# Queries and keys kept on chip in every attention layer: two parity-masked key copies in place of eight masked ones and of a DRAM round trip

## The chip, the cores and the metric

The kernel runs on all 8 cores of one Trainium2 chip. Each core takes 4 of the 32 batch elements (b = 0 to 3), holds all weights itself and exchanges nothing with the others. The metric is the device time in microseconds of the slowest core.

## The reference, cut to what matters

For each batch element x is 128 tokens by 256 features. Four blocks follow one another:

```python
x = x + tanh(g_x[0]) * cross(ln(x), ctx)     # 16 heads of 16: q = x Wq + bq, k = ctx Wk + bk, v; softmax(q k / 4) v; Wo, bo
x = x + tanh(g_f[0]) * ragged(ln(x))         # 8 heads of 32; 4 slices of tokens see 256, 128, 64, 32 features; own layernorm, biases
x = x + tanh(g_x[1]) * (ln(x) * decayed_sum(ctx * ctx))
x = x + tanh(g_f[1]) * relative(ln(x))       # 16 heads of 16, softmax((q k + shift(q p)) / 4) v, no biases; then mixture of experts
# experts: x2 = ln(src); top 4 of 32 experts by sigmoid; h = relu(x2 keys[e]); out = sum over e of gate * (h values[e])
```

`p` are projected sinusoids of 255 relative positions. `shift` picks, for query i and key j, the product of q[i] with position i - j.

## The kernel before, in words

Work is cut into 12 steps n: four batch elements of the cross layer, four of the ragged, four of the relative. A step has units u of four heads: 4 units in the cross and the relative layer, 2 in the ragged. A list scheduler, `timetable()`, runs while the program is built. It knows every stage with its inputs, an assumed duration and an urgency, and writes out one fixed order of stages for each of the five engines; semaphores keep the dependences. The whole order can therefore shift when a stage or its assumed cost is changed.

The stages of one step, with their lines:

- `norm` and `rstd` on VectorE and GpSimd normalise x; `input_T` (L702) transposes it on TensorE and ScalarE copies it out.
- `qk` (L708) projects keys, then queries, in f32 into the two halves of PSUM bank 3, 16 records for 8 matmuls. `high` on ScalarE writes the f16 high part (L943 with the bias for cross and ragged, L939 without for relative). `low` on VectorE writes the f16 remainder (L1135, L1130) and frees the bank. Both go to `parts` (printed `qk_parts`), in 3 slots.
- Cross and ragged: a head has 16 or 32 features, so a matmul over all 128 rows would mix heads. `mask` (L1152, VectorE) therefore writes a copy of keys, high and low, for each head of the 128 rows, zero outside that head: 8 multiplies of 128x512 for each cross step (two parts of four), 4 for each ragged step. The copies lie in tiles that are free then: `rel_shifted` and `qk_stack` for cross, the last experts' slices of `keys_hi` and `keys_lo` for ragged. `scores` (L786) is three matmuls of 512 columns over 128 rows: high x high, high x low, low x high.
- Relative: `store` (L562, L565, SyncE) writes the parts to DRAM in three transfers, `load` (L574) reads them back stacked, so that one 64-row slice holds a head's 16 features four times, high and low beside each other. `rel` (L769) multiplies a half unit's two heads with the stacked positions: two matmuls of 256 columns into bank 6; it waits until the last half unit was copied out. `rel_copy` (L954, ScalarE) copies the bank to `rel_rows`, of which there are two; SyncE stores it to DRAM (L579) and loads it back shifted (L589). `scores` (L782) is four matmuls of 128 columns over 64 rows. The positions themselves are stacked through DRAM once (L594, L600).
- `max` (L1167; L1164 for relative) and `exp` (L965; L963), `transpose` (L795), `copy_pT` (L1173 or L972), `values` (L806), which is four matmuls into four 32-column groups of the array, then `inverse`, `heads` (L1185), `out` (L821) and `update`.

Beside it, 16 chunks of expert weights are loaded on SyncE and split into high and low parts by GpSimd and ScalarE (L651, L999, L658).

The experts run over two groups of two batch elements, 16 pairs of experts each. `hidden` (L868) is 12 and `outputs` (L889) 12 matmuls of 256 columns for each pair, with `hid_high` (L1019), `hid_low` (L1231) and `added` (L1244) behind them. The first group needs the relative layer of b = 0 and 1 only; the attention of b = 2 and 3 is interleaved with it.

## Time and profile before

| what | value |
|---|---|
| median of 3 runs | 315.93 us (313.36 to 316.17) |
| profiled execution | 313.25 us, span of its slowest core 311.5 us |
| busy: PE, weight loads, DVE, ACT, POOL | 248.2, 180.1, 230.8, 152.4, 108.1 us |
| moved by DMA | 33.18 MB |
| spans of the 8 cores | 303.6 to 311.5 us |

PE is TensorE, DVE VectorE, ACT ScalarE, POOL GpSimd, SP SyncE. A busy time is a sum over instructions of one engine, overlap counted once; PE matmuls are pipelined and their ends modelled. The granted clock is TensorE's, 1.00 standing for 2.4 GHz and 0.50 for 1.2 GHz.

### The profile page before, as it was taken

The page shows a single profiled execution, that of the slowest core. Times are in us where ns is not written, and L with a number is a line of the kernel's source. Part 1 is how long each engine was busy: PE and PEld are TensorE (multiplying, and loading weights), DVE is VectorE, ACT ScalarE, POOL GpSimd, SP SyncE. Part 2 cuts the span into 40 slices and gives each one's busy share as a digit, 9 for nine tenths or more (in the row PEclk, how much of TensorE's full clock was granted, in tenths as well). Part 3 has the DMA queues.
Part 4 walks back from the last instruction along what each step waited for, and adds up shares of the span by engine and source line. Part 5 has one row for each costly group of instructions (what it writes and reads, how often), then busy time and mean ns, then how long its engine had stood idle before and what let it go on. Part 6 is the DMA issues. An engine that isn't in the chain of part 4 may idle for free.

```text
span 311.5 us, 5888 instructions; the slowest of 8 cores (303.6 to 311.5 us)
## 1 busy us (share of the span) xinstructions
PE 248.2 (80%) x1824; PEld 180.1 (58%) x1824; DVE 230.8 (74%) x710; ACT 152.4 (49%) x543; POOL 108.1 (35%) x155
## 2 busy tenths in 40 slices
PE   0674699695795747957788957799999999999994
PEld 0663466364563425733536533467767877888883
DVE  1677949997899988474632677446879999988886
ACT  2226559587557365433576783742347613222220
POOL 3239502588677678765652042100000011000000
PEclk9988979999979955885756795559999999999999
DMA  4997000275622041486887866430054000100000
GB/s 139 261 345 238 3 0 2 64 141 113 158 67 69 22 115 39 114 254 201 227 231 209 249 179 192 137 102 0 2 170 137 3 2 0 35 0 3 2 0 34
DMA packets 42781, 33.18 MB, mean 107 GB/s; under 512 B 2432, under 2 KB 41600, under 8 KB 42624
## 3 DMA queue, kind: packets, MB, share of 16 engines
q1 hardware_dynamic: 42320, 32.74, 37.4%
q8 instruction: 15, 0.25, 0.3%
q10 hardware_dynamic: 432, 0.08, 0.1%
q14 instruction: 14, 0.11, 0.1%
HBM read 21.28 MB, written 11.53 MB: 105 GB/s over the span
## 4 chain that ended last, share of the span: by engine, by line
PE 43%; DVE 24%; DMA 11%; issue 9%; ACT 8%; SPq 2%; POOL 1%; DVEq 0%; ACTq 0%
PE bank L868 13%; PE bank L889 11%; PE bank L708 5%; DMA shape_constants<-in_fixed 4%; DVE qk_stack L1152 3%; DVE neg_max L1167 3%; PE bank L795 3%; PE bank L821 2%; DVE t L1244 2%; ACT probs L965 2%; PE bank L769 2%; DMA rel_scratch<-rel_rows 2%; DMA qk_stack<-qk_scratch 2%; ACT probs L963 2%; DMA rel_shifted<-rel_scratch 2%
## 5 line engine op out<-in xcount | busy, mean ns | idle before, releaser
L1244 DVE SCALAR_TENSOR_TENSOR t<-bank,gate,t 128x256 f32<-128x256 f32 x124 | 53.0, 476 | 5.5 <-PE bank L889 5.3
L889 PE MATMUL bank<-vals_hi,ctxT 128*128 128x256 f16 x256 | 49.7, 277 | 1.0 <-DVE t L1244 0.5
L1019 ACT ACTIVATE ctxT<-bank 128x512 f16<-128x512 f32 x32 | 19.1, 597 | 57.8 <-PE bank L889 36.4
L965 ACT ACTIVATE probs<-bank,neg_max 128x128 f32<-128x128 f32 x96 | 33.9, 368 | 23.4 <-DVE neg_max L1167 20.3
L628 POOL TENSOR_TENSOR var<-mean_var,eps 128x1 f32<-128x1 f32 x28 | 6.8, 241 | 97.9 <-DVE mean_var L1058 97.4
L889 PE MATMUL bank<-vals_lo,ctxT 128*128 128x256 f16 x128 | 35.4, 276 | 0.0
L795 PE MATMUL bank<-shape_constants,probs 128*128 128x128 f32 x160 | 29.7, 317 | 3.0 <-ACT probs L963 2.7
L954 ACT ACTIVATE rel_rows<-bank 128x512 f32<-128x512 f32 x32 | 18.9, 592 | 23.2 <-PE bank L769 22.4
L1231 DVE SCALAR_TENSOR_TENSOR ctxT<-bank,ctxT 128x512 f16<-128x512 f32 x32 | 21.9, 684 | 10.2 <-ACT ctxT L1019 10.1
L889 PEld LDWEIGHTS bank<-vals_hi,ctxT 128*128 128x128 f16 x256 | 25.5, 100 | 6.5 <-issue 2.4
L795 PEld LDWEIGHTS bank<-shape_constants,probs 128*128 128x128 f32 x160 | 22.3, 164 | 10.4 <-issue 4.0
L868 PE MATMUL bank<-x2T_hi,keys_hi 128*128 128x256 f16 x128 | 25.4, 281 | 1.1 <-DVE ctxT L1231 1.1
L868 PE MATMUL bank<-x2T_hi,keys_lo 128*128 128x256 f16 x128 | 25.4, 282 | 0.0
L868 PE MATMUL bank<-x2T_lo,keys_hi 128*128 128x256 f16 x128 | 25.4, 282 | 0.0
L963 ACT ACTIVATE probs<-rel_shifted,neg_max 128x128 f32<-128x128 f32 x64 | 24.8, 392 | 1.3 <-DVE neg_max L1164 0.7
L1164 DVE CUSTOM_DVE_ANT_0 rel_shifted<-bank,rel_shifted 128x128 f32<-128x128 f32 x64 | 14.7, 286 | 12.8 <-DMA rel_shifted<-rel_scratch 12.3
L769 PE MATMUL bank<-pos_stack,qk_stack 64*128 64x256 f16 x64 | 16.0, 342 | 9.3 <-ACT rel_rows L954 6.2
L1173 DVE COPY probsT<-bank 128x512 f32<-128x512 f32 x28 | 19.0, 684 | 5.1 <-PE bank L795 4.3
L1167 DVE TENSOR_REDUCE neg_max<-bank 128x4 f32<-128x512 f32 x24 | 16.2, 681 | 5.1 <-PE bank L786 5.0
L965 ACT ACTIVATION_READ_ACCUMULATOR probs<-bank,neg_max 128x1 f32 x96 | 19.8, 206 | 0.0
L806 PE MATMUL bank<-probsT,v 128*32 128x128 f32 x320 | 17.3, 310 | 1.2 <-DVE yT L1185 0.6
L658 POOL TENSOR_TENSOR vals_lo<-vals_staged,vals_hi 128x512 f16<-128x512 f32 x12 | 14.1, 1174 | 10.9 <-ACT vals_hi L999 10.9
(146 smaller groups left out, 545.4 us busy)
## 6 DMA issues: line engine op xcount, KB each, us to landing
rel_scratch<-rel_rows SPq DMA_DIRECT2D x16, 512.0 KB, 3.5
rel_shifted<-rel_scratch SPq DMA_DIRECT2D x16, 256.0 KB, 3.8
keys_staged<-in_keys SPq DMA_DIRECT2D x24, 128.0 KB, 4.2
vals_staged<-in_values SPq DMA_DIRECT2D x12, 256.0 KB, 4.8
qk_stack<-qk_scratch SPq DMA_DIRECT2D x4, 512.0 KB, 5.5
cross_weights<-in_cross_weights SPq DMA_DIRECT2D x2, 512.0 KB, 8.8
ragged_weights<-in_ragged_weights SPq DMA_DIRECT2D x1, 1024.0 KB, 14.4
relative_weights<-in_relative_weights SPq DMA_DIRECT2D x2, 512.0 KB, 9.1
```

The source lines that it names most:

```text
L769: ins = nc.tensor.matmul(bF[:, i * RELP:(i + 1) * RELP], stack[half(p), batch(n) % STACKS, 0, r, t, :], pos[half(p), r, t, :], start=True, ...
L795: ins = nc.tensor.transpose(banks[pT_bank(k)][:, i * S:(i + 1) * S], pr[:, k % 2, i, :], m["ident"])
L868: ins = nc.tensor.matmul(banks[hidden_bank(q)][:, j * width:(j + 1) * width], keys[kp][:, k, CHUNK * c + j, :], x2p[xp][:, k, group * widt ...
L889: ins = nc.tensor.matmul(banks[bank][:, t * D:(t + 1) * D], hT[q % 2][hp][:, j * width + t * P:j * width + (t + 1) * P], vals[vp][:, e, :] ...
L954: nc.scalar.activation(relrow[:, u % 2, 2 * i:2 * i + 2, :], bF[:].rearrange("p (h r) -> p h r", h=2), ACT.Copy).then_inc(rel_copied, 1)
L963: ins = nc.scalar.activation(pr[:, k % 2, i, :], bd[:, u, i], ACT.Exp, scale=-1.0, bias=nmax[:, k % 2, i:i + 1], accum_out=sums[:, b, h:h ...
L965: ins = nc.scalar.activation(pr[:, k % 2, i, :], banks[score_bank(k)][:, i * S:(i + 1) * S], ACT.Exp, bias=nmax[:, k % 2, i:i + 1], accum_ ...
L1019: nc.scalar.activation(hT[q % 2][0], banks[hidden_bank(q)][:], ACT.Relu).then_inc(h_hi, 1)
L1167: nc.vector.tensor_reduce(nmax[:, k % 2], banks[score_bank(k)][:].rearrange("p (h s) -> p h s", h=4), AX, ALU.max, negate=True).then_inc(m ...
L1173: nc.vector.tensor_copy(prT[:, k % 2], banks[pT_bank(k)][:].rearrange("p (h s) -> p h s", h=4)).then_inc(pT_copied_dve, 1)
L1231: nc.vector.scalar_tensor_tensor(hT[q % 2][1], banks[hidden_bank(q)][:], 0.0, hT[q % 2][0], ALU.max, ALU.subtract).then_inc(h_ready, 1)
L1244: nc.vector.scalar_tensor_tensor(acc[:, b], part, own, acc[:, b], ALU.mult, ALU.add).then_inc(y_added, 1)
```

## The change

The DRAM round trip, its scratch tensors and the masked copies by head go away. Of keys there are now two copies, `own_keys`, one zero in the odd heads and one in the even (by `odd_even`, a scale of 0 or 1 for each row). They are written straight from PSUM: ScalarE the two high parts and the query's, VectorE the two low parts and the query's. All layers then compute scores over a slice of 32 rows (cross, relative: two heads, one of each parity) or 64 rows (ragged), by queries against both copies. Positions get the same two copies. Biases of queries and keys are added on TensorE: once, the bias columns are transposed (`bias_T`) and split (`bias_high`, `bias_low`), and then two 8-row matmuls for each 128x128 result add them. A unit's heads now share a row slice and a 32-column group of the output (`members`), so `values` takes two cross or relative units at once, alternating between their column groups. `probsT` has 4 buffers in place of 2, the parts 4 slots in place of 3.

```diff
-STACKS = 3
-SLOTS = 3
+SLOTS = 4
@@ timetable
+    add("pe", "bias_T", 0, 0, 100, [("scale_queries", 0, 0)])
+    add("act", "bias_high", 0, 0, 200, [("bias_T", 0, 0)])
+    add("dve", "bias_low", 0, 0, 200, [("bias_high", 0, 0)])
...
-        add("pe", "qk", n, 0, 1800, [("input_copy", n, 0), ("scale_queries", 0, 0), ("scale_wq", layer, 0)], takes=3)
+        add("pe", "qk", n, 0, 1800 if rel else 2250, [("input_copy", n, 0), ("scale_queries", 0, 0), ("scale_wq", layer, 0), ("bias_low", 0, 0)], takes=3)
...
-        for part in range((2, 1, 0)[layer]):
-            add("dve", "mask", n, part, 800, [("low", n, 0)] + ([("scores", n - 2, units(n) - 1)] if b >= 2 else []))
-            add("sp", "store", n, 0, 1950, [("low", n, 0)] + early, moves=1460, last=360)
-            add("sp", "load", n, 0, 500, [("store", n, 0), ...
...
-                    add("pe", "rel", n, h, 220, [("load", n, 0), ("pos_load", 0, 0), ("rel_copy", *half)])
+                    add("pe", "rel", n, h, 650, [("low", n, 0), ("pos_low", 0, 0), ("rel_copy", *half)])
...
-            add("pe", "scores", n, u, 240 if rel else 700, [operands] + ...
+            add("pe", "scores", n, u, 650, [("low", n, 0)] + ...
@@ members, rows
     if kind(n) == RAGGED:
-        return [(r, u, 0, 4 * u + r) for r in range(GROUPS)]
-    t, p = u // 2, u % 2
-    return [(r, t, p, 8 * t + 2 * r + p) for r in range(GROUPS)]
+        return [(2 * u + q, t, 0, 4 * t + 2 * u + q) for t in range(KT) for q in range(2)]
+    return [(u, t, p, 8 * t + 2 * u + p) for t in range(KT) for p in range(2)]
+def rows_of_unit(n, u):
+    width = P // units(n)
+    return slice(u * width, (u + 1) * width)
+def value_units(n, u):
+    return (u,) if kind(n) == RAGGED else (u - 1, u)
@@ SyncE: store_parts, load_stack, store_positions, load_positions are gone
@@ GpSimd, ahead of its first rstd
+                pool.wait_ge(ident_loaded, 16)
+                nc.gpsimd.tensor_copy(bias_rows[:], m["ident"][0:8, 0:8].unsqueeze(2).to_broadcast([8, 8, S])).then_inc(bias_rows_set, 1)
@@ TensorE
+                def bias_T():
+                    pe.wait_ge(bq_scaled, 2)
+                    pe.wait_ge(ident_loaded, 16)
+                    nc.tensor.transpose(bQK[0:8, 0:P], m["cols"][:, 0:4, :].rearrange("p i t -> p (i t)"), m["ident"]).then_inc(bias_T_done, 1)
+                def proj_biased(n, i, ps, w, src):
+                    if kind(n) == RELATIVE:
+                        return proj_T(ps, w, src)
+                    for t in range(KT):
+                        for k in range(KT):
+                            nc.tensor.matmul(ps[:, t, :], w[:, k, t * P:(t + 1) * P], src[:, k, :], start=(k == 0), stop=False)
+                        for part in range(2):
+                            ins = nc.tensor.matmul(ps[:, t, :], bias_parts[:, part], bias_rows[:, 4 * kind(n) + 2 * i + t], start=False, stop=(part == 1))
+                    return ins
...
+                terms = ((0, 0), (0, 1), (1, 0))
@@ rel_products
-                    for i, (r, t, p, head) in enumerate(members(n, h // 2)[2 * (h % 2):2 * (h % 2) + 2]):
-                        ins = nc.tensor.matmul(bF[:, i * RELP:(i + 1) * RELP], stack[half(p), batch(n) % STACKS, 0, r, t, :], pos[half(p), r, t, :], start=True, stop=True)
+                    rows = rows_of_unit(n, u)
+                    for i, (part, pos_part) in enumerate(terms):
+                        ins = nc.tensor.matmul(bF[:].rearrange("p (q r) -> p q r", q=2), queries[rows, n % SLOTS, part, t, :], pos[rows, pos_part, :, t, :], start=(i == 0), stop=(i == 2))
@@ scores
+                    for t in range(KT):
+                        for i, (part, key_part) in enumerate(terms):
+                            ins = nc.tensor.matmul(bank[:, 2 * t * S:2 * (t + 1) * S].rearrange("p (q s) -> p q s", q=2), queries[rows, n % SLOTS, part, t, :], own_keys[rows, n % SLOTS, key_part, :, t, :],
+                                                   start=(i == 0), stop=(i == 2))
@@ values
+                    done = value_units(n, u)
+                    for i in range(4):
+                        for j in done:
+                            r, t, p, h = members(n, j)[i]
+                            ins = nc.tensor.matmul(psY[32 * r:32 * r + 32, t, :], v[:, b, p, t * P + 32 * r:t * P + 32 * r + 32], prT[:, unit_index(n, j) % 4, i, :], ...
@@ ScalarE, high_parts (four 128x128, or two 128x256 for relative, before)
+                    for q in range(2):
+                        nc.scalar.activation(own_keys[:, n % SLOTS, 0, q], psK, ACT.Identity, scale=odd_even[kind(n)][:, q:q + 1])
+                    nc.scalar.activation(queries[:, n % SLOTS, 0], psQ, ACT.Copy).then_inc(qk_hi, 1)
@@ VectorE, low_parts (four 128x128, or two 128x256 for relative, before); mask_keys is gone
+                    for q in range(2):
+                        nc.vector.scalar_tensor_tensor(own_keys[:, n % SLOTS, 1, q], psK, odd_even[kind(n)][:, q:q + 1], own_keys[:, n % SLOTS, 0, q], ALU.mult, ALU.subtract)
+                    nc.vector.tensor_tensor(queries[:, n % SLOTS, 1], psQ, queries[:, n % SLOTS, 0], ALU.subtract).then_inc(qk_split, 1)
```

The wait of the last weight chunks for the ragged layer's scores (L997) falls away, as their slices hold no masked keys any more.

## Rows read from the trace of the kernel before

**Rows 1.** Stretches: busy of PE, PEld, DVE, ACT, POOL; clock, DMA share, GB/s

```profile
17.00:45.00 28.00, 19.39 (x113) 13.10 (x113) 20.62 (x46) 14.43 (x69) 14.39 (x16) 0.86 0.44 149
45.00:70.00 25.00, 21.80 (x180) 13.77 (x178) 23.22 (x62) 20.21 (x90) 12.54 (x20) 1.00 0.32 65
70.00:126.00 56.00, 38.74 (x248) 27.01 (x252) 47.98 (x123) 32.38 (x129) 41.80 (x58) 0.83 0.35 85
126.00:200.60 74.60, 56.39 (x336) 34.86 (x337) 40.16 (x178) 43.88 (x142) 32.46 (x42) 0.68 0.70 202
200.60:209.50 8.90, 8.36 (x42) 5.55 (x41) 4.43 (x22) 5.46 (x21) 0.00 (x0) 0.51 0.37 115
209.50:311.50 102.00, 96.33 (x882) 79.21 (x880) 86.53 (x245) 32.76 (x88) 1.77 (x4) 1.00 0.10 30
```

**Rows 2.** Shares of the chain that ended last, 0 to 70 us

```profile
by line: DMA shape_constants<-in_fixed 19.5%; DVE qk_stack L1152 12.9%; ACT probs L965 10.1%; issue 9.5%; DVE neg_max L1167 5.1%; PE bank L786 4.6%; DVE probsT L1173 3.7%; PE bank L795 3.6%; ACT qk_parts L943 2.9%; PE bank L735 2.6%; PE ban
```

**Rows 3.** The same, 70 to 126 us

```profile
by line: issue 21.8%; PE bank L708 14.0%; DVE neg_max L1167 9.6%; DVE qk_parts L1135 7.8%; DVE keys_lo L1152 6.1%; DVE keys_hi L1152 4.8%; DVE t L1066 4.2%; DVE aux_all L1066 3.7%; POOL rstd L630 3.0%; PE bank L786 2.6%; DVE probsT L1173 2.
```

**Rows 4.** The same, 126 to 200.6 us

```profile
by line: PE bank L708 10.0%; issue 8.9%; DMA rel_scratch<-rel_rows 8.2%; DMA qk_stack<-qk_scratch 8.1%; ACT probs L963 7.6%; DMA rel_shifted<-rel_scratch 7.4%; PE bank L769 6.6%; PE bank L821 5.5%; ACT rel_rows L954 4.7%; DMA qk_scratch<-qk
```

**Rows 5.** The masks alone (L1152) by stretch: DVE busy, count, clock, DMA

```profile
17.00:45.00 28.00, 9.31 (x16) 0.86 0.44 149
45.00:70.00 25.00, 4.74 (x8) 1.00 0.32 65
70.00:126.00 56.00, 10.37 (x16) 0.83 0.35 85
```

**Rows 6.** Low parts, groups by line and shape: busy us, mean ns of one

```profile
L1135 DVE SCALAR_TENSOR_TENSOR qk_parts<-bank,cols,qk_parts 128x128 f16<-128x128 f32 x32 | 8.9, 341 | 3.3 <-ACT qk_parts L943 3.3
L1130 DVE TENSOR_TENSOR qk_parts<-bank,qk_parts 128x256 f16<-128x256 f32 x8 | 3.0, 418 | 4.3 <-ACT qk_parts L939 4.3
```

**Rows 7.** Position products (L769) before and after the experts start: PE, PEld busy

```profile
126.00:200.60 74.60, 13.09 (x50) 3.04 (x50) 0.68 0.70 202
200.60:311.50 110.90, 2.94 (x14) 0.79 (x14) 0.96 0.12 37
```

**Rows 8.** Relative scores (L782), the same

```profile
126.00:200.60 74.60, 4.64 (x40) 3.25 (x40) 0.68 0.70 202
200.60:311.50 110.90, 2.60 (x24) 1.62 (x24) 0.96 0.12 37
```

**Rows 9.** Values (L806), after the experts start

```profile
200.60:311.50 110.90, 3.20 (x64) 1.32 (x64) 0.96 0.12 37
```

**Rows 10.** Timeline of PE, a position product between expert matmuls: start, us

```profile
224.05 0.27 PE L889 MATMUL bank<-vals_hi,ctxT 128*128 128x256 f16 x1
224.25 0.39 PE L769 MATMUL bank<-pos_stack,qk_stack 64*128 64x256 f16 x2
224.57 0.39 PE L868 MATMUL bank<-x2T_hi,keys_hi 128*128 128x256 f16 x2
```

**Rows 11.** Timeline of PE, position products beside scores

```profile
172.96 0.39 PE L769 MATMUL bank<-pos_stack,qk_stack 64*128 64x256 f16 x1
172.97 0.39 PE L782 MATMUL bank<-qk_stack 64*128 64x128 f16 x2
```

**Rows 12.** The chain at the relative layer's start and later: start, us, what

```profile
127.52 0.60 SPq L562
...
128.80 2.69 DMA qk_scratch<-qk_parts
...
131.57 6.04 DMA qk_stack<-qk_scratch
137.62 0.14 issue
...
155.73 6.10 DMA rel_scratch<-rel_rows
```

**Rows 13.** The chain in the last experts

```profile
299.92 1.31 PE bank L868 x12
```

**Rows 14.** Timeline of VectorE at the start

```profile
19.10 0.35 DVE L1048 TENSOR_SCALAR rows<-rows,tanh_gates 128x256 f32<-128x256 f32 x1 [2.02 <-DMA shape_constants<-in_fixed]
```

202 lines of the change are left out of this document (64 added, 138 removed).

## Prediction

> **What bounds the kernel now.** I read the stretches first, because the share of busy time over the whole span mixes stages with different limits. Rows 1 divide the span where the work changes: cross until 70 us, ragged until 126, the relative layer of b = 0 and 1 until 200.6, experts with the rest of attention behind that. [rows 1] Then I read the chain of work that ended last for each of these stretches, since it tells which of the busy engines was waited for.
>
> The reader is to see four limits. In 17 to 45 us no engine is full (PE 19.4, DVE 20.6 of 28 us). In 45 to 70 PE (21.8 of 25 at full clock) and DVE (23.2) are both nearly full. In 70 to 126 DVE is the limit (48.0 of 56; PE 38.7). In 126 to 200.6 none is full (PE 56.4, DVE 40.2 of 74.6), the DMA engines are at 0.70 and TensorE has a mean clock of 0.68. From 200.6 PE is full to the end: 8.4 of 8.9 us at clock 0.51, then 96.3 of 102 at 1.00. [rows 1]
>
> The chain agrees. Mask copies (L1152) are 12.9% of 70 us, 9.0 us [rows 2], and 6.1 + 4.8 = 10.9% of 56 us, 6.1 us [rows 3]: 15.1 us of chain. Between 126 and 200.6 the chain spreads over the projections, both DRAM trips and the position products. [rows 4]
>
> **The change part by part.** All is summed against the profiled execution (313.25 us, span 311.5) and then carried to the median, 315.93 us, which is 2.7 higher.
>
> *Masks.* 40 of the 48 copies run between 17 and 126 us, for 9.3 + 4.7 + 10.4 = 24.4 us of DVE. [rows 5] The other 8 lie before 17 us, where VectorE soon waits for a transfer anyway, until 19.1. [rows 14] Not all of the 24.4 us is worth time: the chain counts 15.1. Of that some 4 us lie in 45 to 70 us, where PE, at 21.8 of 25 us, comes next, so I take half of those 4. Masks give **-13**. The bounds are -6.5, if ScalarE's exponentials (10.1% of the chain up to 70 us [rows 2]) or PE step in for half of it, and -20, if the copies of 17 to 45 and 70 to 126 us (19.7 us) come off whole.
>
> *High and low parts.* VectorE did four instructions of 341 ns for a cross or ragged step, 1.36 us; now it does two fused ones and one plain one of 128x256. The plain one has a row, 418 ns; a fused one over 256 columns isn't below it, nor above two of 341. So a step costs 1.25 to 1.8 us, near the lower end since the fixed part is paid three times in place of four: no change there. [rows 6] In the relative layer two become three, on VectorE (+0.4 to 0.7) and on ScalarE alike, about 0.9 us a step; two steps lie in the chain before the experts: **+1.8**.
>
> *Biases.* The last experts do 12 matmuls of 256 columns in 1.31 us, so 109 ns each at full clock. [rows 13] Eight matmuls of 128 columns for a cross or ragged `qk` then take 8 x 0.055 = 0.44 us, if few rows are no cheaper than many; at most 0.87 at half clock. Eight steps: 3.5 us of PE. Projections (L708) are 14.0% of the chain in 70 to 126 [rows 3], three or four biased steps in all: **+1.5** (0 to 3.5). The new start chain (transpose, ScalarE, VectorE, each with one small instruction, then the first `qk`; and a copy on GpSimd ahead of the first `rstd`, with that norm queued behind it) can delay the first `qk` by 0 to 3 us. VectorE's wait until 19.1 us for the constants covers it [rows 14]; without that cover it costs its 3 us. I take 0.
>
> *Scores in cross and ragged.* Three matmuls of 512 columns become six of 256: 1536 columns before and after, as a matmul's time goes by its columns. What may be new is the change of array shape. With a position product between expert matmuls the next expert matmul starts 0.52 us after the last one; 0.11 of it is the last one's own and 0.22 two products of 256 columns. [rows 10] The remaining 0.19 us is what two changes of shape cost. 24 units of full-height scores become slices: 4.6 us of PE, a third of it on the path: **+1.5** (0 to 4.6). The Trainium skill, TensorEngine Tiling (Array Packing), Key Properties, states that changing the tiling mode drains TensorE, which speaks against this change. By that rule and the whole 4.6 on the path the sum below would be 3 us later; with no such drain 1.5 earlier. The trace agrees with the rule, at 0.19 us for a pair of changes.
>
> *Values.* Four 32-column matmuls went to four column groups; now two groups alternate. 8 units took 3.20 us, 0.40 each [rows 9]; with half as many groups this stays at 0.40 or at most doubles. The nearest row shows them overlapped, and I take a third more, +0.12 us a unit. In cross and ragged, 24 units, 3 us, a third on the path: **+1** (0 to 9.6). Batching two units makes the first wait for the second; four `probsT` buffers cover this, and the gain or loss is below 1 us either way.
>
> *Cross and ragged together:* -13 + 1.5 + 1.5 + 1 = **-9**.
>
> *Relative layer before the experts (126 to 200.6).* For b = 0 the parts are ready when SyncE issues the first store at 127.52; store 2.69 us, load 6.04 us, and the chain comes back to TensorE at 137.62. Without the trip the product can follow at once: -10.1. SyncE also loses its three issues a step (0.60 us for one) that stand ahead of a `rel_scratch` store, and that store, 6.10 us long in the chain, was in flight beside the stacks' transfers. [rows 12] All `rel_scratch` stores together are 8.2% of 74.6 us of chain, and the DMA engines stand at 0.70. [rows 1, 4] I take two issues, 1.2, and a bit over half of that one store, 3.3: -4.5 (0 to -7). What is late next is PE. A position product has 3 x 512 columns in place of 2 x 256: 1024 more, 0.43 us at full clock and 0.85 at half. L769 is 6.6% of this chain, 4.9 us or 8 products of 0.6. [rows 4] 8 x 0.43 = 3.4 to 8 x 0.85 = 6.8; at the middle, **+5.1**. The relative scores have 1536 columns in place of 512, the same 0.43 to 0.85 more, but are done while the shifted rows still travel: one in the chain, +0.6. Values +0.5, parts +1.8 (above). Together -10.1 - 4.5 + 5.1 + 0.6 + 0.5 + 1.8 = **-6.6** (-14 to +8; the upper end is rival C).
>
> *Experts.* PE is full here [rows 1], so each added column counts. 64 records of L769 in the whole are 32 products; 14 records stand here with some lost, 8 products. [rows 7] 24 records of L782 are 6 units. [rows 8] (8 + 6) x 0.43 = 6.0, and 8 units of values x 0.12 = 1.0: +7. VectorE can't take over as the limit, having 86.5 of 102 us. [rows 1] The first 8.9 us run at clock 0.51 [rows 1]; at full clock from the start they would save 4.3. PE is denser ahead of them now, so I take 1 off: **+6** (+3 to +12, where the upper end has all 16 products and 8 units here).
>
> Sum: -9 - 6.6 + 6 = -9.6. The profiled execution goes to 303.7 us, the median to **306.3 us**, -3.0%.
>
> **The rivals.** A is this forecast.
>
> B, the relief is worth more. Masks come off with -20, and PE, with more columns and fewer waits, gets full clock in the relative layer: products +3.4 there, and the experts start at full clock. For it: 45 to 70 us shows clock 1.00 with PE busy 21.8 of 25. Against it: 126 to 200.6 had PE busy three quarters of the time and yet 0.68. [rows 1] Sum: -20 + 4 - 10 + 3 = -23, **293 us**.
>
> C, slower: TensorE becomes the limit of the relative layer at its low clock. Place: 126 to 200.6. 25 products and 10 units of scores stand there [rows 7, 8], 35 x 0.43 = 15 us of added columns at full clock, 22 us at 0.68. PE was busy 56.4 [rows 1], which makes 78.5, more than the stretch has; with two fifths of the present idle time kept (7), less 3 us of overlap, the stretch goes from 74.6 to 82, +7.5. With cross and ragged at -9 and the experts at +8: +6.5, **322 us**. It decides from where this stretch takes more than 77.6 us, since then -9 and +6 are eaten. For it: products are handed on one by one through a single bank, so they can't be crowded together. Against it: idle PE time is 18 us and the wait for the stacks was over 10 of PE's worst delay.
>
> D, the masks are hidden anyway: -6.5 for them, the costs of +4, -4 and +7: 0.5, **316 us**. For it: 17 to 45 us has no full engine. Against it: 15.1 us of masks stand in the chain. [rows 2, 3]
>
> E, slices overlap. Scores of one unit and position products of another lie in different rows; if TensorE runs them at once the added columns are partly free. For it: two of the kernel's 64-row matmuls started 10 ns apart, a product and a score. [rows 11] Against it: within a unit all six share their rows, and among expert matmuls there is no partner. With 10 units of scores in the relative layer and 3 beside products later, about 13 x 0.43 = 5.6: **301 us**. The Trainium skill, TensorE: Matmul & The Clock Gate, Part 3, states the rule that matmuls in distinct row groups run concurrently; the trace agrees at that one place.
>
> That the change doesn't do what it says is no rival of its own: the wait for the stacks and all mask copies are absent from the new code. The new order written by the scheduler can move any of these by a few us.
>
> **How the numbers follow.** Chances: A 0.38, B 0.25, C 0.17, D 0.13, E 0.07. About 1% (3 us) is what a measurement of this kernel tells from no change. A, B and E are faster by more: 0.70, less a little of A's slower edge and more of D's faster edge, 0.70. D gives most of "within 1%": 0.13. Slower: 0.17. For the range, B's 293 with its bounds goes to about 288, and C counts up to 321; what is left out is the half of C above and B's far end, under 0.2. The range is 288 to 321; A's own is 299 to 312.
>
> **What would show it.** In the profile after: no L1152 and no `qk_stack`; DVE's total down by some 24 us to 207; moved bytes down by 5 MB; the first position product of b = 0 within 2 us of its low part; first expert matmul at 200.6 - 9 - 6.6 = 185 us; from there to the end 117 us in place of 110.9, PE still full; TensorE's clock in the relative stretch 0.7 to 0.85. I am wrong if the first expert matmul stands later than 195 (then C, to be seen as PE full at clock 0.5 to 0.7), if it stands before 175 (then B), or if the stretch of experts grew by over 12 us, which would mean that slices cost more than their columns.

## The result, and the profile after

The change made the kernel slower. Beside each other on one chip, five runs each, it took 346.48 us in the median (336.9 to 349.6) and the kernel before 314.14 (313.4 to 316.2); the ratio is 1.078, with a 95% interval of 1.064 to 1.092. The prediction was 306.3 us, range 288 to 321. The profiled execution took 340.78 us, with a span of 338.9 on its slowest core (core 4), against 313.25 and 311.5 before. Medians here and below take in every execution, while ratios and the table of all cores hold undisturbed ones alone, so where the two differ the ratio is the figure to use.

The stretches come first, as for the kernel before. These rows answer to [rows 1]; the cuts follow the work (relative projections of b = 0 from 125 us, first expert matmul at 206.6).

```profile
17.00:45.00 28.00, 27.13 (x118) 18.02 (x120) 9.70 (x23) 10.69 (x50) 14.03 (x16) 1.00 0.41 124
45.00:70.00 25.00, 25.00 (x117) 16.68 (x114) 8.67 (x17) 12.56 (x63) 0.00 (x0) 1.00 0.00 1
70.00:126.00 56.00, 52.29 (x410) 38.37 (x409) 40.48 (x121) 36.25 (x143) 35.33 (x55) 0.97 0.21 57
126.00:206.60 80.60, 65.20 (x346) 39.52 (x345) 47.75 (x179) 44.89 (x149) 48.51 (x61) 0.67 0.43 125
206.60:338.90 132.30, 126.94 (x1010) 96.39 (x1010) 97.23 (x295) 48.24 (x131) 5.08 (x7) 0.94 0.17 53
```

VectorE is relieved as planned: 9.70 + 8.67 us of 53, where it had 20.62 + 23.22. Yet the relative layer starts no earlier, because TensorE is now busy for 52.13 of these 53 us, and completes only 117 records in the 25 us where it completed 180. The rows print a clock of 1.00 there. That can't be trusted, and the pitch of the matmuls shows why. Timeline of TensorE after, start and length in us: the same instructions before and after 71.6 us.

```profile
55.01 1.46 PE L760 MATMUL bank<-masked_keys,query_parts 32*128 32x256 f16 x6
56.40 1.11 PE L770 MATMUL bank<-shape_constants,probs 128*128 128x128 f32 x4
...
78.41 0.66 PE L770 MATMUL bank<-shape_constants,probs 128*128 128x128 f32 x4
79.05 0.82 PE L760 MATMUL bank<-masked_keys,query_parts 32*128 32x256 f16 x6
```

Six score matmuls take 1.46 us at 55 us (1.39 until the next starts) and 0.82 at 79; four transposes of an unchanged shape take 1.11 and 0.66. All 49 such pitches that the eight cores show before their first record of the clock are 1.39 us. So TensorE was at 1.2 GHz up to 71.6 us on this core. The trace has a record of the clock only where it changes, and the page prints 1.00 until the first one. That first record, a rise to the full clock, stands at 49 to 74 us on the eight cores after, and at 11 to 24 us before. So the row to compare with 45 to 70 us of [rows 1] is one at half clock. The Trainium skill, TensorE: Matmul & The Clock Gate, Part 1 (The HAM clock gate), says that the clock follows how busy TensorE has been lately. By the printed busy time the trace speaks against this as the whole rule: busy 25.00 of 25 us, and half clock; before, busy 21.80 of 25, and full clock. The printed time also holds what TensorE loses when the height of its operands changes (measured under "Bias height and late weights"), so this comparison alone doesn't decide it.

The chain of waits, shares by line, answers to [rows 2], [rows 3] and [rows 4]. The first row is 0 to 126 us, the second 126 to 206.6.

```profile
by line: PE bank L692 20.4%; PE bank L760 15.0%; PE bank L770 10.1%; PE bank L784 8.0%; PE bank L723 6.7%; PE bank L694 6.0%; PE bank L799 4.4%; DMA gates<-in_gates 4.1%; issue 3.9%; DVE masked_keys L1108 1.9%; PE bank L731 1.9%; PE bank L8
by line: PE bank L745 16.2%; issue 9.9%; PE bank L770 7.5%; PE bank L677 6.0%; ACT probs L935 5.7%; DVE aux_all L1044 5.1%; PE bank L799 5.0%; PE bank L723 5.0%; PE bank L760 4.6%; PE bank L784 3.7%; DVE x_all L1074 3.4%; POOL rstd L599 2.8
```

The masks (12.9% and 10.9%) and the trip of the stacks (8.1%) are gone from it, and TensorE has taken their place throughout. Next come the position products L745, relative scores L760 and values L784, each before and after the experts start; they answer to [rows 7], [rows 8] and [rows 9].

```profile
126.00:206.60 80.60, 20.70 (x48) 4.06 (x48) 0.67 0.43 125
206.60:338.90 132.30, 14.99 (x48) 3.67 (x48) 0.94 0.17 53
...
126.00:206.60 80.60, 10.95 (x60) 5.75 (x60) 0.67 0.43 125
206.60:338.90 132.30, 7.24 (x48) 4.32 (x48) 0.94 0.17 53
...
126.00:206.60 80.60, 7.52 (x96) 4.94 (x96) 0.67 0.43 125
206.60:338.90 132.30, 4.27 (x64) 3.23 (x64) 0.94 0.17 53
```

Of 32 products (96 records) 16 now lie among the experts, where 8 had been, and they take 15.0 us instead of 2.9. The scores there went from 2.6 to 7.2, the values from 3.2 to 4.3. That is 17.8 of the 21.4 us by which the experts' stretch grew, from 110.9 to 132.3, while the pace of the experts themselves is as before [rows 13]: 1.31 us for 12.

The low parts cost what was priced. These two groups answer to [rows 6]: a step is 2 x 476 + 414 ns = 1.37 us.

```profile
L1108 DVE SCALAR_TENSOR_TENSOR masked_keys<-bank,parity_of,masked_keys 128x256 f16<-128x256 f32 x24 | 10.4, 476 | 6.0 <-ACT query_parts L916 5.9
L1109 DVE TENSOR_TENSOR query_parts<-bank,query_parts 128x256 f16<-128x256 f32 x12 | 5.0, 414 | 0.0
```

Last, the expert weights. In the timeline of SyncE no chunk is issued for 80 us, since the fourth one waits for the decayed sums, which the scheduler put behind almost all of ragged. Before, that chunk was issued at 59.8 us (core 4).

```profile
23.71 0.43 SPq L542 DMA_DIRECT2D selw<-in_selw  x1
103.54 0.88 SPq L552 DMA_DIRECT2D ctx_squares<-in_keys  x2
```

The timeline of TensorE shows the first expert matmul, released by GpSimd's split of weights. The idle time just before it is 2.45 us here and on core 0, and 0.7 to 1.1 us on the other six cores.

```profile
206.61 0.59 PE L846 MATMUL bank<-x2T_hi,keys_hi 128*128 128x256 f16 x2 [2.45 <-POOL vals_lo L627]
```

And these are GpSimd's last splits (count, shortest/median/longest in ns, first and last start in us); before, the last one started at 190.2 on the same core.

```profile
L627 POOL TENSOR_TENSOR vals_lo<-ctx_squares,vals_hi x4: 1155/1182/1376, 118.5 to 219.8; 128x512 f16<-128x512 f32 x4
```

### The profile page after: what moved, and what is told of

It is laid out like the page before. It is cut to its first block, busy times and chain, and to the rows that moved or that the text cites. A ratio compares the mean times of both kernels' runs of the same rounds, so it can differ in the third digit from the quotient of the medians.

```text
span 338.9 us, 6157 instructions; the slowest of 8 cores (322.9 to 338.9 us)
## 1 busy us (share of the span) xinstructions
PE 304.9 (90%) x2025; PEld 214.3 (63%) x2025; DVE 210.7 (62%) x662; ACT 156.4 (46%) x541; POOL 109.2 (32%) x156
## 2 busy tenths in 40 slices
DMA packets 34542, 27.95 MB, mean 82 GB/s; under 512 B 2128, under 2 KB 33616, under 8 KB 34384
## 4 chain that ended last, share of the span: by engine, by line
PE 74%; DVE 12%; issue 5%; ACT 4%; POOL 2%; DMA 2%; ACTq 0%; DVEq 0%
PE bank L846 12%; PE bank L867 12%; PE bank L760 9%; PE bank L745 8%; PE bank L692 8%; PE bank L770 7%; PE bank L784 5%; PE bank L723 4%; PE bank L799 3%; PE bank L677 2%; PE bank L694 2%; DVE t L1203 2%; DMA gates<-in_gates 2%; ACT probs L935 1%; DVE aux_all L1044 1%
## 5 line engine op out<-in xcount | busy, mean ns | idle before, releaser
L1203 DVE SCALAR_TENSOR_TENSOR t<-bank,gate,t 128x256 f32<-128x256 f32 x124 | 53.4, 477 | 15.3 <-PE bank L867 10.6
L867 PE MATMUL bank<-vals_hi,ctxT 128*128 128x256 f16 x256 | 50.5, 278 | 1.2 <-DVE t L1203 0.8
L760 PE MATMUL bank<-masked_keys,query_parts 32*128 32x256 f16 (+1 forms) x240 | 41.7, 334 | 0.6 <-ACT probs L937 0.5
L745 PE MATMUL bank<-pos_parts,query_parts 32*128 32x512 f16 x96 | 35.7, 491 | 1.8 <-ACT rel_rows L926 1.4
L770 PE MATMUL bank<-shape_constants,probs 128*128 128x128 f32 x160 | 31.9, 341 | 1.5 <-ACT probs L935 1.3
L760 PEld LDWEIGHTS bank<-masked_keys,query_parts 32*128 32x128 f16 (+1 forms) x240 | 22.7, 111 | 14.6 <-issue 7.0
L770 PEld LDWEIGHTS bank<-shape_constants,probs 128*128 128x128 f32 x160 | 23.0, 174 | 11.0 <-issue 8.3
L1190 DVE SCALAR_TENSOR_TENSOR ctxT<-bank,ctxT 128x512 f16<-128x512 f32 x32 | 21.9, 683 | 11.4 <-ACT ctxT L991 11.4
L915 ACT ACTIVATE masked_keys<-bank,parity_of 128x256 f16<-128x256 f32 x24 | 10.1, 470 | 36.0 <-PE bank L694 29.6
L1129 DVE COPY probsT<-bank 128x512 f32<-128x512 f32 x28 | 19.2, 686 | 10.9 <-PE bank L770 6.7
L784 PE MATMUL bank<-probsT,v 128*32 128x128 f32 x320 | 24.0, 308 | 2.1 <-DVE probsT L1129 1.4
## 6 DMA issues: line engine op xcount, KB each, us to landing
relative_weights<-in_relative_weights SPq DMA_DIRECT2D x2, 512.0 KB, 10.7
```

The costliest lines, as they stand in the source:

```text
L745: ins = nc.tensor.matmul(bF[:].rearrange("p (q r) -> p q r", q=2), queries[rows, n % SLOTS, part, t, :], pos[rows, pos_part, :, t, :], sta ...
L760: ins = nc.tensor.matmul(bank[:, 2 * t * S:2 * (t + 1) * S].rearrange("p (q s) -> p q s", q=2), queries[rows, n % SLOTS, part, t, :], own_ ...
L770: ins = nc.tensor.transpose(banks[pT_bank(k)][:, i * S:(i + 1) * S], pr[:, k % 2, i, :], m["ident"])
L784: ins = nc.tensor.matmul(psY[32 * r:32 * r + 32, t, :], v[:, b, p, t * P + 32 * r:t * P + 32 * r + 32], prT[:, unit_index(n, j) % 4, i, :] ...
L867: ins = nc.tensor.matmul(banks[bank][:, t * D:(t + 1) * D], hT[q % 2][hp][:, j * width + t * P:j * width + (t + 1) * P], vals[vp][:, e, :] ...
L1129: nc.vector.tensor_copy(prT[:, k % 4], banks[pT_bank(k)][:].rearrange("p (h s) -> p h s", h=4)).then_inc(pT_copied_dve, 1)
```

## The experiments

Three causes stood against each other: the low height of the new matmuls (the number of rows that they read, and with it the clock), their added columns, and the new order of work. Times below are medians; each ratio is to the kernel before on the same chip, which stood at 312.7 to 313.8 us there.

### Height: four runs

**Scores of cross and ragged over 128 rows.**

```diff
-                    rows = rows_of_unit(n, u)
+                    rows = rows_of_unit(n, u) if kind(n) == RELATIVE else slice(0, P)
```

> The changed kernel with the score matmuls of the cross and the ragged layer over all 128 rows instead of 32 or 64 (so they no longer keep the heads of a slice apart; the relative layer is as it was). Same number of matmuls, same 256 columns each, same waits and order. Theory A, the height of a matmul's operands decides how soon TensorE is granted its full clock: in the changed kernel six score matmuls took 1.39 us (half clock) up to 71.6 us on cores 0 to 4 although TensorE was busy throughout; here they take 0.8 us from about 25 us on, the stretch up to the first input transpose of the relative layer gets some 15 to 20 us shorter, and the time falls from 346 to about 325 us. Theory B, the additional dependencies or the order of work or plain chance kept the clock low: no change, 340 to 348 us, the pitch of six stays 1.39 us up to about 70 us. A second rival, height costs by itself at equal clock (a slice is cheaper or dearer than a full operand): the pitch at full clock differs from 0.76 to 0.82 us.

Measured: 325.96 us, ratio 1.037 (1.030 to 1.044). The first rise of the clock stands at 26 to 38 us.

**All scores and products over 128 rows** (`rows = slice(0, P)` in `scores` and `rel_products`).

> As the run before, and the relative layer's products and scores over all 128 rows as well. Theory A: besides the gain of the first two layers, the half clock that ruled the relative layer in the changed kernel from 138 us on disappears or shortens, the stretch from the relative layer's first scores to the first expert matmul goes from 80.6 us towards 70 and the experts' stretch from 132.3 to about 125; 305 to 315 us in all. Theory B: as the changed kernel, 340 to 348 us.

Measured: 310.51 us, ratio 0.992 (0.987 to 0.996). The heads of a slice are no longer kept apart, but not one instruction was taken out, no wait and no column, and the kernel is 8% faster than the changed one. Theory B falls.

**The kernel before with low scores.**

```diff
-                            own = cross_keys[slot][:, p::2, j, cols]
+                            own = cross_keys[slot][low, p::2, j, cols]
...
-                        yield parts[:, n % SLOTS, 0, i, cols], own
+                        yield parts[low, n % SLOTS, 0, i, cols], own
```

> The kernel before with one edit: the 512-column score matmuls of the cross and the ragged layer read only rows 0 to 31 (cross) or 0 to 63 (ragged) of queries and masked keys, so the other heads' scores are left out. Masks, copies, counts, columns and order are those of before. Theory A: the clock rises later than the 11 to 23 us of before, the stretch 45 to 126 us runs partly at half clock and the time grows by 5 to 20 us, to 320 to 335 us. Theory B: no change, 313 to 316 us.

Measured: 318.17 us, ratio 1.016 (1.010 to 1.022): between the two theories, above B's 313 to 316 us and under A's 320 to 335. A's sign is missing too: the first rise is about as early as before (12 to 27 us). TensorE then falls back for longer, with 207 us at full clock in the mean of the cores against 219. Low scores alone do harm, though not 7.8%.

**No bias matmuls.**

```diff
-                    if kind(n) == RELATIVE:
+                    if True:
                         return proj_T(ps, w, src)
```

> The changed kernel without the 64 bias matmuls over 8 rows (the biases of queries and keys are left out). If these short-height matmuls, 10.7 us of TensorE's time in the changed kernel, are what keeps the clock low, the clock rises near 25 us and the time falls by 20 us or more, to under 328 us. If they cost only their own time, 7 to 8 us of it before the clock rises in a stretch where TensorE is busy throughout, the time falls by 5 to 9 us, to 337 to 341 us. If the layers are bound elsewhere, by under 2 us.

Measured: 323.03 us, ratio 1.027 (1.021 to 1.033), so the first of the three cases: far more than the 7 to 8 us of their own. The first rise stands at 12 to 17 us on six cores, at 55 and 58 on the other two. What is left open is whether their work or their height did it.

### Bias height and late weights

**Bias matmuls over 128 rows**, 120 of them zero.

```diff
-        bias_parts, bias_rows = sb("bias_parts", [8, 2, P], F16), sb("bias_rows", [8, 8, S], F16)
+        bias_parts, bias_rows = sb("bias_parts", [P, 2, P], F16), sb("bias_rows", [P, 8, S], F16)
...
+                nc.gpsimd.memset(bias_parts[:], 0.0).then_inc(bias_rows_set, 1)
-                nc.gpsimd.tensor_copy(bias_rows[:], m["ident"][0:8, 0:8].unsqueeze(2).to_broadcast([8, 8, S]))
+                nc.gpsimd.tensor_copy(bias_rows[:], m["ident"][:, 0:8].unsqueeze(2).to_broadcast([P, 8, S]))
```

> The changed kernel with its 64 bias matmuls read over 128 rows, 120 of them zero, instead of 8 (the same result, the same count and columns). The run without bias matmuls was 23 us faster than the changed kernel, with 10.7 us of their own time in it, and the full clock was granted on four of eight cores from 19 to 27 us on. Theory H, what these matmuls cost beyond their time is their low height: 5 to 15 us faster than the changed kernel, 331 to 341 us, with a full clock before 30 us on some cores. Theory W, it is the added work: 344 to 348 us.

Measured: 322.56 us, ratio 1.025 (1.017 to 1.033). The count, columns and result are those of the changed kernel, and it gives back as much as leaving the matmuls out, and more than the 331 to 341 us that Theory H expected. The first rise stands at 12 to 23 us. Two stretches of this run (core 4, columns as above) against the changed kernel's first two:

```profile
17.00:45.00 28.00, 24.93 (x217) 19.20 (x218) 17.49 (x37) 20.93 (x98) 14.14 (x16) 1.00 0.54 167
45.00:70.00 25.00, 23.02 (x197) 17.16 (x197) 20.46 (x57) 17.12 (x71) 12.66 (x20) 1.00 0.00 1
```

TensorE finishes 217 and 197 records where the changed kernel finished 118 and 117, and is less busy doing it. Its 32-row scores run at full clock here. Timeline of TensorE in this run (core 6):

```profile
37.33 0.82 PE L761 MATMUL bank<-masked_keys,query_parts 32*128 32x256 f16 x6
38.08 0.65 PE L771 MATMUL bank<-shape_constants,probs 128*128 128x128 f32 x4
```

The tall matmuls changed a second thing, which shows at equal clock. Each pair of bias matmuls stands between full-height projections. Timelines of TensorE, both at full clock, first the changed kernel (core 4), then this run (core 6):

```profile
84.26 0.28 PE L694 MATMUL bank<-bias_rows,bias_parts 8*128 8x128 f16 x2
84.47 0.71 PE L692 MATMUL bank<-xnT,ragged_weights 128*128 128x128 f32 x4
85.12 0.28 PE L694 MATMUL bank<-bias_rows,bias_parts 8*128 8x128 f16 x2
...
42.70 0.28 PE L695 MATMUL bank<-bias_rows,bias_parts 128*128 128x128 f16 x2
42.81 0.66 PE L693 MATMUL bank<-ctxT,cross_weights 128*128 128x128 f32 x4
43.31 0.28 PE L695 MATMUL bank<-bias_rows,bias_parts 128*128 128x128 f16 x2
```

From pair to pair it is 0.86 us over 8 rows and 0.61 over 128, for the same columns, so going down in height and up again costs about 0.24 us. At half clock the medians over all cores are 1.47 and 1.17, 0.30 apart. For 32 pairs that is 7.8 to 9.6 us of TensorE, in stretches where it is busy for 52.13 of 53 and 52.29 of 56 us. The relative layer's projections start 19.8 us earlier in this run (104.2 against 124.0, mean of the cores). By this estimate about half of that gain is the changes of height themselves, and the rest goes with the earlier clock.

**Decayed sums early.**

```diff
-STAGE_HASTE = dict.fromkeys(WEIGHTS, -60000)
+STAGE_HASTE = dict.fromkeys(WEIGHTS, -60000) | dict.fromkeys(("decayed", "decayed_copy"), 60000)
```

> The changed kernel with one line of its planner changed, so that the four decayed sums of context and their copies come as soon as they can instead of just before the relative layer. In the changed kernel the fourth chunk of expert weights waited for the last of these copies until 103.5 us, the last chunk was issued at 184 and GpSimd split weights until 205 us; the first expert matmul came at 206.6. Theory S, the late weights are part of the loss: chunks are issued from about 60 us on as in the kernel before, and the time falls by 4 to 10 us, to 336 to 342. Theory C, TensorE's clock and its added columns are the loss and the weights lie beside them: within 3 us of 346.

Measured: 327.63 us, without an interval, and more than Theory S expected. The fourth chunk is issued at 37.8 us instead of 103.5, and the first rise of the clock also comes earlier, at 40 to 59 us. So this run mixes both causes, and the next one adds early sums to tall bias matmuls.

**Both together.**

> The changed kernel with its bias matmuls over 128 rows and the decayed sums early, nothing else. Alone the first took the changed kernel from 346 to 322.6 us and the second to 327.6. If they are separate causes (clock in cross and ragged; late expert weights), both together come to 303 to 312 us. If both worked by one cause, an earlier full clock (the early sums, too, had the full clock 18 us earlier than the changed kernel), the second adds little: 318 to 323 us.

Measured: 313.06 us, ratio 0.986 (0.979 to 0.994). With the clock put right, the sums still bring the ratio from 1.025 to 0.986, 3.9 points or 12 us. Each brings a gain of its own. Where it lies can be read from the table below: against the run with tall bias matmuls alone, the relative layer starts later (114.9 against 104.2 us), the first expert matmul comes at the same time (181.6 and 181.9), and the experts' stretch is 6.1 us shorter, with 39 records of products in it in place of 48 (core 4). How much is weights in time and how much the new order isn't parted. The last split of weights in this run (core 4):

```profile
L628 POOL TENSOR_TENSOR vals_lo<-ctx_squares,vals_hi x4: 1153/1158/1416, 72.0 to 162.5; 128x512 f16<-128x512 f32 x4
```

It is done 57 us earlier than in the changed kernel. One line of the planner and a taller operand turn +7.8% into -1.4%.

### The relative layer alone

**Relative change on the kernel before**, cross and ragged untouched: parity-masked keys and positions, `store`, `load` and the positions' trip gone, products and scores over `rows = slice(32 * u, 32 * u + 32)`.

> The kernel before with the change made in the relative layer alone: parity-masked keys and positions, no trip of the stack through DRAM, products of three matmuls of 512 columns and scores of six of 256 over 32 rows; cross and ragged as before. The prediction's sum for this part was 9.6 us faster than before, 304 us. Theory A (half the clock and three times the columns in the relative layer, and its last two batches inside the experts' stretch): the projections of the relative layer begin at 122 us as before, the first expert matmul comes at 198 to 205, the experts' stretch takes 125 to 133 instead of 111, and the time is 326 to 338 us.

Measured: 329.47 us, ratio 1.055 (1.046 to 1.063), in the range. The expectation names 9.6 us as the prediction's sum for this part, but that was the sum of the whole; for this part it was -6.6 + 6, so -0.6, where about +17 was measured.

**One product matmul in place of three** (`for i, (part, pos_part) in enumerate(((0, 0),))`).

> The run with the change in the relative layer alone (329.5 us; 11 to 15 us of it in the experts' stretch, 116 to 121 us on cores with 103 to 111 before), with one product matmul instead of three for each pair of heads: the two that multiply a low part are left out, 32 matmuls of 512 columns instead of 96. Theory P, the added columns of the products sit on TensorE's path, most of all between the experts' matmuls: 64 matmuls fewer at 0.22 us of own time at full clock and 0.43 at half are 14 to 20 us of TensorE time, and 8 to 14 us go from the run, to 316 to 321 us. Rival O, the order of work or the low height is the loss and not the columns: over 325 us.

Measured: 317.4 us, ratio 1.010 (1.002 to 1.019). The columns cost 4.4 points, 14 us, as Theory P had it.

**Products and scores over 128 rows** (`rows = slice(0, P)`).

> The run with the change in the relative layer alone, with its products and scores over all 128 rows instead of 32 (heads are no longer kept apart; same matmuls, columns, waits). In the run over 32 rows TensorE was at half clock from 141 to 166 us on the fastest cores and to 186 us on the slowest, busy all the time. Theory A, height decides: the clock returns by about 155 us, the first expert matmul comes 4 to 8 us earlier than 195 to 198, the time is 320 to 326 us. Rival, the half clock there comes from what ran before (a stretch with gaps), and height does nothing: 328 to 331 us.

Measured: 312.28 us, ratio 0.995 (0.991 to 0.999), 6.0 points or 19 us less. The height counts, as Theory A had it, at about twice the size that it expected. All busy times from 126 us to the first expert matmul, of the 32-row run and of this one (core 4):

```profile
126.00:198.30 72.30, 66.93 (x342) 39.88 (x339) 37.92 (x169) 42.21 (x135) 30.65 (x40) 0.76 0.43 128
```

```profile
126.00:190.60 64.60, 56.84 (x370) 39.40 (x370) 38.47 (x171) 42.15 (x135) 34.35 (x44) 0.94 0.50 143
```

More records, 10 us less of TensorE, clock 0.94 instead of 0.76; the other engines do the same work. Changes of height have their share here too: the 32-row run changes height 36 times in this stretch and about 66 times in all, this one never. At 0.20 us (two changes among the experts' f16 matmuls: 0.10 on the product, 0.10 on the expert matmuls before it) to 0.30 us for each two changes, that is an estimate of 7 to 10 of the 19 us, so no run says how much the clock alone is worth.

**Values in pairs** (`for i in range(4): for j in done:` over units u - 1 and u), since the 32-row units put all value matmuls of a unit into one group of 32 output rows.

> The run with the change in the relative layer alone (329.5 us), now with the value matmuls of two units issued alternately and four slots of transposed probabilities, as the changed kernel does. In that run a unit's eight value matmuls all wrote the same 32 rows and the 320 value records took 31.4 us of TensorE, against 17.3 before and 24.0 in the changed kernel. Theory V, this pacing is a part of the loss that belongs to the layout by 32-row groups: 31 goes to about 22 us, half of it on the path, 3 to 7 us faster, 322 to 327 us. Rival, these matmuls lie beside other work: 328 to 331 us.

> The same with products and scores over all 128 rows (heads are not kept apart). Unpaired this took 17 us off (329.5 to 312.3). If height and pairing are separate causes, both gains add: 305 to 309 us, which is 4 to 8 us under the kernel before and near the prediction's 9.6 us for the relative layer. If pairing only helped where the clock was low, 311 to 313 us.

Measured: 326.21 us, ratio 1.038 (1.028 to 1.048), and 309.09 us, ratio 0.987 (0.976 to 0.997). Value matmuls alone over the whole span (core 4), unpaired and paired; before they took 17.3 us on its slowest core:

```profile
0.00:320.00 320.00, 31.37 (x320) 19.75 (x320) 0.90 0.30 87
```

```profile
0.00:323.00 323.00, 20.23 (x320) 12.20 (x320) 0.89 0.31 87
```

Pairing brings 1.7 points at 32 rows and 0.8 at 128, with intervals that overlap those of the unpaired runs, so its size is uncertain; height brings 6.0 points unpaired and 5.1 paired.

### Versions that beat both

**Cross and ragged with masked queries over 128 rows**, relative layer of before.

```diff
+                    for u in range(units(n)):
+                        mask = (halves if kind(n) == RAGGED else quarters)[:, u:u + 1]
+                        nc.vector.tensor_scalar(own_queries(n, u), parts[:, n % SLOTS, 0].rearrange("p i w -> p (i w)"), mask, None, ALU.mult).then_inc(queries_masked, 1)
```

> The kernel before, its relative layer untouched. Cross and ragged split two parity-masked key copies straight from PSUM as in the changed kernel, but the score matmuls stay over 128 rows: VectorE writes one copy of the queries for each unit, zero outside its 32 or 64 rows (4 multiplies of 128x512 in a cross step, 2 in a ragged one, in place of 8 and 4 for keys). The query bias stays in the splits, the key bias is left out, since it adds the same number to all scores of a row and drops out of the softmax. Theory A (clock and columns of slices were the loss, less masking is a gain): in the run with everything over 128 rows the relative layer's projections began at 110 to 115 us against 122 to 125 before; here 108 to 115, and with the relative layer and experts as before 300 to 308 us. Rival D, the masks that are left hold the path as the old ones did, or were hidden: 311 to 316 us.

Measured: 302.77 us, ratio 0.967 (0.961 to 0.972).

**The same, scores over slices, no masks.**

> The run with cross and ragged masked by queries over 128 rows (302.8 us), but with the changed kernel's own way of scores: 32- or 64-row slices of queries and parity-masked keys, no mask step at all. Biases are in the splits, so there is no matmul over 8 rows. Theory H1, any low height keeps the clock down: full clock comes after 40 us, and the time is 306 to 320 us although 24 multiplies of VectorE are gone. Theory H2, only the 8-row bias matmuls do that (with these made tall, slices of 32 rows ran at full clock from 30 to 95 us): the clock is as early as in that run, and the time is 297 to 302 us.

Measured: 305.59 us, ratio 0.968 (0.959 to 0.978). The first rise stands at 11 to 15 us on seven cores, at 32 on the other. By its ratio it equals the run before it. The clock is early, as H2 had it, while the time lies nearer to H1, so this doesn't decide between them; what the 24 saved multiplies gain and what 39 changes of height before the relative layer lose isn't parted. On balance slices cost nothing in cross and ragged here.

**The changed kernel with all of it put right.**

> The changed kernel with four things put right, as found by the runs so far: scores and products over 128 rows with one masked copy of the queries for each unit (VectorE, 0.35 us each); query bias matmuls over 128 rows; key bias left out, as it drops out of the softmax; decayed sums early, so that expert weights are ready. If these are the whole loss but for the added columns of the products in the experts' stretch (12 to 15 us), it comes out at 300 to 308 us. If something else is behind it, over 313 us.

Measured: 303.97 us, ratio 0.967 (0.959 to 0.976).

**The masked-query kernel with paired cross values.**

> The run with cross and ragged masked by queries over 128 rows (302.8 us), with the value matmuls of two cross units issued alternately. Theory V: 1 to 3 us faster, 300 to 302 us. Rival: same within 1 us.

Measured: 301.98 us, ratio 0.963 (0.956 to 0.970): the fastest, not told apart from 302.77.

### All cores in one table

Means over the eight cores of each profiled execution, from the traces, in us. The last column is the time spent at full clock.

```
kernel                      first rise  relative  first     experts'  end    at full
                            of clock    proj. b0  expert    stretch          clock
before                        19.0       123.4     198.3     110.1    308.4   219
changed                       64.2       124.0     203.0     129.1    332.1   208
all over 128 rows             33.0       110.7     183.0     123.8    306.7   250
bias matmuls over 128         16.3       104.2     181.9     128.5    310.4   232
bias over 128, sums early     16.2       114.9     181.6     122.4    304.0   244
relative alone, 32 rows       15.9       122.1     198.1     122.3    320.4   245
relative alone, 128 rows      17.2       123.5     188.2     119.1    307.2   256
relative, paired, 32          18.1       122.4     199.7     121.6    321.3   226
relative, paired, 128         15.2       123.4     186.1     117.7    303.8   255
masked queries, old relative  15.6       112.0     184.4     113.3    297.7   238
the same, paired values       17.0       110.4     188.5     109.9    298.5   211
```

## Why the prediction was wrong

By stretches, in the means of the table: cross and ragged took 0.6 us more where 9 less was forecast, the relative layer up to the first expert matmul 4.1 more where 6.6 less was, and the experts' stretch 19.0 more where 6 more was.

**Masks, -13: not contradicted, but no run takes the masks alone.** With bias matmuls tall and the sums early, the relative layer's projections start at 114.9 us, 8.5 earlier than before; with masked queries 11.4 earlier. The sum for cross and ragged was -9. VectorE's total fell from 230.8 to 210.7 us, near the 207 forecast, and 27.95 MB were moved against 33.18.

**Biases, +1.5 (0 to 3.5): the step that failed.** It priced them by columns "if few rows are no cheaper than many", and left out the change of shape to which the very next term, the scores, gives 0.19 us a pair. Each of the 32 pairs of 8-row matmuls goes down in height and up again. With that, the 0.24 to 0.30 us measured above, a pair takes 0.36 us of TensorE at full clock and 0.51 at half, 11 to 16 us for all, where at most 7 was reckoned. Little of it could be hidden, where the prediction put under half of the biases' time on the path: from 17 to 70 us TensorE was busy for 52.13 of 53 us, and at half clock. I asked which levels the clock had in each stretch of before, and never whether the new instructions would let it rise. Made tall, the same matmuls bring the ratio from 1.078 to 1.025, 17 us, about half of it the changes of height by the estimate above.

**Scores, +1.5: same fault, smaller.** The price of 0.19 us was fair: six scores and the four transposes behind them take 1.345 us over 32 rows and 1.092 over 128 at full clock, 0.25 apart. The share was not: "a third on the path" can't hold where TensorE has nothing idle. And the sentence "a matmul's time goes by its columns" holds at a given clock: six scores take 0.82 or 1.46 us. Over 128 rows they let the clock rise at 26 to 38 us even with low biases. Both effects are in that run's 4.1 points.

**The new order, "a few us": under-priced.** I named the scheduler's order as able to move any term, and didn't read in the diff that `decayed` has no reason left to come early. It cost 12 us once the bias matmuls were tall.

**Relative layer before the experts, -6.6.** From projections to first expert matmul it went from 74.9 to 79.0 us, +4.1. The gain was there: the chain comes to the first product within a microsecond or two of its low part, at about 130 us in place of 137.6 [rows 12]; with biases and sums put right the stretch is 66.7, -8.2; with 128 rows and pairing alone 62.7, -12.2. The loss goes with the late sums: with tall bias matmuls the stretch takes 77.7 us with late sums and 66.7 with early ones. The layer then starts 10.7 us later, though, and the first expert matmul comes no earlier, so what exactly the late weights hold up isn't shown. In the runs with the relative layer alone it takes 76.0 us over 32 rows and 64.7 over 128. The clock of this stretch as a whole, 0.67, was no lower than the 0.68 of before. The products' columns were priced too low as well: 5.1 us here and 3.4 among the experts, where leaving out two of three product matmuls gave 14 us.

**Experts, +6 (+3 to +12).** Measured +19.0 in the mean of the cores, +12.3 with biases and sums put right. The price was fair: with the clock put right 39 product records take 10.6 us here, 0.82 for a product of three, against 2.94 for 7 products before, 0.42 each, so 0.40 more where I had 0.43. Their number was not: in the changed kernel all 16 products and 8 units of scores lie here, the case of the upper end, and partly at half clock. I had set the alarm at over 12 us of growth, "slices cost more than their columns". It went off, but in this stretch the reading is right only in part: most of the growth is in the number of products and scores, and tall bias matmuls alone leave it at 128.5 us.

**Rival C** had its place right. The stretch of the relative layer took 80.6 us, over the 77.6 from which it was to decide, with clock 0.67. Its total of 322 kept cross and ragged at -9 and the experts at +8, though, where +0.6 and +19.0 were measured; those two parts failed. B had TensorE denser in the relative layer and so at full clock; it was a little denser there, busy 65.20 of 80.6 us, and the clock stayed at 0.67.

By parts, as ratios to before: cross and ragged in slices, query bias in the splits and key bias left out, -3.2%; the relative layer, paired, +3.8%; low bias matmuls +5.3% (changes of height and clock together); late sums +3.9%. That is +9.8% where +7.8% was measured; about 2% overlap or lie within the intervals.

What stays open: whether the clock is kept down by low operands as such or by the many changes between low and tall ones. The runs changed both together. Counted in the traces, the matmuls before the relative layer change height about 103 times in the changed kernel (first rise at 64.2 us in the mean of the cores), 107 with early sums alone (46.2 us), 64 times with tall scores and low biases (29.5 and 33.0 us), 38 to 44 times with bias matmuls tall or left out, with low scores in the kernel before, or with slices without bias matmuls (16 to 26 us), and never in the kernel before (19.0). So the count orders the first rises about as well as the height does. Between the last two rows of the table the time at full clock also differs by 27 us with no height changed, so the order of work moves the clock as well. No run took the columns out of the experts' stretch with the clock right.

## What to carry over

Price a matmul three times: by its columns, by its change of height against its neighbours (0.20 to 0.30 us here for down and up), and by what it does to TensorE's clock for all work near it. Where slices by rows save copies, keep the small helper matmuls at full height by zero rows, which cost no time here and save the changes, and compare matmul pitches at the same line, not busy time, to see which clock ran. After any change of a list scheduler's inputs, look at which early steps lost their urgency and what waits for them.

## What the runs showed of the hardware

- TensorE stayed at half clock until 49 to 74 us on all eight cores, on core 4 while busy for 52.13 of 53 us; the same instruction stream with 64 small matmuls over 128 instead of 8 rows had the full clock at 12 to 23 us.
- A pair of 8-row matmuls between full-height ones cost 0.24 us more at full clock and 0.30 at half than the same pair over 128 rows. A 32-row product between the experts' f16 matmuls cost 0.20 more than one over 128.
- Over 128 instead of 32 rows, 96 products and 96 scores of the relative layer went with a clock of 0.94 instead of 0.76 in the stretch and took 19 us from the kernel, 7 to 10 of them for changes of height by the estimate above.
- Value matmuls whose outputs share one group of 32 rows took 31.4 us for 320 records, alternating between two groups 20.2, over four groups 17.3.
- The profile prints full clock until the first change on record, which was wrong for up to 74 us.
